# Router logits on four column groups, a new order in the shared stage, and a last stage inside the same block

## Chip, cores, metric

One NeuronCore of a Trainium2 chip runs the whole program. The metric is device microseconds of one execution. All data are fp32.

## What is computed

The reference is a small vision tower over 2048 tokens (S = 8 images of N = 256 tokens) of width D = 256:

```python
h = layernorm(patchify(x) @ Wtok) * gamma
h = h + attention(layernorm(h))        # 16 heads, running sums over the batch axis
h = h + moe(layernorm(h))              # router: xf @ Wg, top 2 of 8 experts; plus a shared expert of width 704
h = h + cosine_attention(layernorm(h)) # softmax over cosine similarities within one image
h = h + tanh(layernorm(h) @ weight @ aux_weight1 @ aux_weight2 + bias)
```

## The kernel before, in words

The work goes through four stages. The first three share one block of instructions per engine; the fourth has a block of its own, so that every engine meets a barrier between them.

**Attention** (`attention_stage`). Sixteen tiles of 128 rows, software-pipelined by hand over `ITER = range(-3, NT + 3)`: in one iteration k each engine runs pieces of tiles k+2 to k-3 in a fixed order. On TensorE (lines 503 to 559) iteration k has, among others, `x2_transpose(k-2)` (L377), `w_transpose(k)` (L464), `cw_transpose(k+1)` (L472), `router(k-2)` (L427) and `weights_of_values(k)` (L489). `router(t)` multiplies the 128 tokens of one tile (stationary operand, 128 columns) by the 8 columns of `wg` (moving operand), two products for D = 256. ScalarE then copies the 8 logits per token into `lg_all` (`move_logits`, L634). `weights_of_values` waits for `wT_ok`, ScalarE's copy of the transposed weights (L645), which starts when `w_transpose` is done. Gate and up products of the shared expert (`sh.gate`, `sh.up`, L981) fill the last iterations.

**Shared expert and routing** (`shared_stage`). Chunks n = 0 to 23 (four groups g of four tiles, six chunks j each; the sixth has 64 columns, and puts two halves of the tokens on two column groups, L986). Per chunk: gate and up on TensorE, silu on ScalarE (L1036), product on VectorE (L1051). After chunk j = 0 and j = 1 of a group, TensorE runs `down(g-1, 0)` and `down(g-1, 1)` (L1013, L1017); VectorE adds each result to `h2_all` (`add_shared`, L1057), and the next `down` waits for that. In between VectorE computes the routing: from all logits (`lg_ok`, L1084) the one-hot choices (L1085 to 1092), then TensorE's counts (`count_slots`, L972, after chunk 5), then the slots (L1121). GpSimd then issues 32 indirect DMAs of rows (L1148) and 32 of tags (L1155), and one load of the tags (L1159). SyncE's weight loads for the routed experts also wait for the last logits (L955).

**Routed experts** (`routed_stage`). NS = 39 tiles of 128 slots in a loop: gate (L114), up (L122), transposes (L130, L1263), down (L139); VectorE scales the result by the tag's weight (L1304), and GpSimd scatters it with an indirect DMA into `ys` (L1231). VectorE needs the tags before its second tile (L1297, `row_of`). The stage opens with `down(3, 0)`, `step(-2)`, `down(3, 1)`, then the steps from -1. At its end SyncE waits for all scatters and loads the two tables of image 0 (L1225).

**Last stage** (`final_stage`). Eight images, pipelined over `ITER = range(-2, S + 4)`. Each needs two tables of `ys` and its rows `h`: `ysum` is the sum of the tables, `hs` the sum with the rows. VectorE makes both for image 0 (`first_sums`, L1596, L1598), GpSimd for the others (`routed_sum` L1534, `row_sum` L1539); GpSimd also raises to powers (`roots`, L1550). Then VectorE's statistics (L1603 to 1618) and normalization (`norm3`, L1625), TensorE's transposes (L1371), row norms (`row_norms`, L1383: a full fp32 product with the identity), `dots` (L1392), VectorE's `similarities` (L1635), ScalarE's exponentials (L1469), `averages` (L1401), `residual4` (L1650), `stats4`, transposes, `outputs` (L1417), tanh, transposes back (L1426), and the sum that is stored (`finish`, L1671). TensorE's first work in the block, the product of two weight matrices (L1432), waits for the first `hs`.

VectorE's order in iteration k of the last stage is stats4(k-2), norm3(k+1), inverse_sums(k-1), stats3(k+2), similarities(k), finish(k-4), residual4(k-1); `first_sums` comes ahead of the loop. So similarities(0) stands behind norm3(1) and stats3(2).

Of the kernel before, what the change touches and what calls it, by code (L numbers as in the profile page):

```python
# [8 lines left out]
F32 = mybir.dt.float32  # L9
# [7 lines left out]
P = 128  # L17
S = 8
# [13 lines left out]
E = 8  # L32
R = N // P
# [12 lines left out]
ARENA = 22000  # L46
# [27 lines left out]
SharedStage = namedtuple("SharedStage", "weights store gate up down tensor silu scalar product vector gpsimd")  # L74
# [90 lines left out]
def attention_stage(nc, ctx, io, keep):  # L165
# [18 lines left out]
    wg = sb("wg", [P, KD, E])  # L184
# [44 lines left out]
    pY, pOT, pX1T, pLg = ps[:, 2048:2304], ps[:, 1536:1792], ps[:, 512:768], ps[:, 0:8]  # L229
# [62 lines left out]
    def tensor(pe, sh):  # L292
# [78 lines left out]
        def x2_transpose(t):  # L371
            ge(pe, s["x2_ok"], t + 1)
            ge(pe, s["lg_ok"], t)
            if t == 0:
                ge(pe, s["h0_ok"], 4)
# [127 lines left out]
        for k in ITER:  # L503
# [41 lines left out]
            if within(k - 2):  # L545
                router(k - 2)
# [14 lines left out]
    def scalar(act, sh):  # L561
# [70 lines left out]
        def move_logits(t):  # L632
            ge(act, s["lg_mm"], t + 1)
            nc.scalar.activation(lg_all[:, t, :], pLg, ACT.Copy).then_inc(s["lg_ok"], 1)  # L634
# [18 lines left out]
        for k in ITER:  # L653
# [27 lines left out]
            if within(k - 3):  # L681
                move_logits(k - 3)
# [213 lines left out]
def shared_stage(nc, ctx, io, keep):  # L896
# [57 lines left out]
    def weights(sp):  # L954
        sp.wait_ge(att["lg_ok"], NT)  # L955
# [47 lines left out]
    def down(pe, g, half):  # L1003

        if g == 0 and half == 0:
            pe.wait_ge(att["h2_ok"], NT)
            pe.wait_ge(att["lg_ok"], NT)
# [13 lines left out]
    def tensor(pe):  # L1021
        up(pe, LEAD)
        for n in range(LEAD + 1, UN):
# [3 lines left out]
            if n == LEAD + 1:  # L1027
                count_slots(pe)
# [9 lines left out]
    def scalar(act):  # L1038
        for n in range(LEAD, UN):
# [19 lines left out]
    def vector(dve):  # L1059
# [24 lines left out]
        dve.wait_ge(att["lg_ok"], NT)  # L1084
# [76 lines left out]
    return SharedStage(weights, store, gate, up, down, tensor, silu, scalar, product, vector, gpsimd)  # L1161


def load_image(sp, keep, t):

    sp.dma_start(keep["yin"][:, t % 4, 0], keep["yb"][0, t]).then_inc(keep["h_in"][t % 4], 16)
    sp.dma_start(keep["yin"][:, t % 4, 1], keep["yb"][1, t]).then_inc(keep["h_in"][t % 4], 16)
# [4 lines left out]
def routed_stage(nc, ctx, io, keep):  # L1172
# [33 lines left out]
    def sync(sp, store):  # L1206
# [18 lines left out]
        load_image(sp, keep, 0)  # L1225
# [11 lines left out]
    def tensor(pe, sh):  # L1237
        sh.down(pe, G - 1, 0)
# [30 lines left out]
        step(-2, 0, -1)  # L1269
        sh.down(pe, G - 1, 1)  # L1270
        run(pe, step, -1)
# [8 lines left out]
    def scalar(act):  # L1280
# [12 lines left out]
        nc.scalar.activation(keep["ut"][:], pU.rearrange("p (c d) -> p c d", c=KD), ACT.Copy)  # L1293

    def vector(dve):
        vector_h(nc, dve, u, 0, 0)
        dve.wait_ge(keep["tags_in"], 16)  # L1297
# [11 lines left out]
def final_stage(nc, ctx, io, keep):  # L1309


    def sb(name, shape, dt=F32):
        return ctx.enter_context(nc.sbuf_tensor(name, shape, dt))
# [33 lines left out]
    with nc.Block() as block:  # L1347

        @block.sync
        def _(sp):  # L1350
            for t in range(1, 4):
                load_image(sp, keep, t)
            for k in range(S + 4):
                if within(k + 4):
                    ge(sp, s["hs_ok"], k + 1)
                    load_image(sp, keep, k + 4)
                if within(k - 4):
                    ge(sp, s["ho_ok"], k - 3)
                    sp.dma_start(ob[k - 4], ho[:, k % 2]).then_inc(o_out[k % 2], 16)
            for par in range(2):  # L1360
                sp.wait_ge(o_out[par], 16 * (S // 2))

        @block.tensor
        def _(pe):
            mm, tr = nc.tensor.matmul, nc.tensor.transpose

            def transposes(out, src):

                for c in range(KD):
                    for r in range(R):  # L1370
                        last = tr(out[:, c * N + r * P:c * N + (r + 1) * P], src[:, r, c * P:(c + 1) * P], ident[:])  # L1371
                return last

            def x3_transpose(t):
                ge(pe, s["x3_ok"], t + 1)
                ge(pe, s["x3T_ok"], t)
                transposes(pT3, x3[:, t % 4]).then_inc(s["x3_tr"], 1)

            def row_norms(t):
                ge(pe, s["rr_ok"], t + 1)  # L1380
                ge(pe, s["row_ok"], t)
                for r in range(R):
                    last = mm(pRow[:, r * P:(r + 1) * P], rr[:, t % 4, 1, r:r + 1].broadcast_to([P, P]), ident[:],  # L1383
                              start=True, stop=True)
                last.then_inc(s["row_mm"], 1)

            def dots(t):
                ge(pe, s["x3T_ok"], t + 1)
                ge(pe, s["sim_ok"], t)
# [459 lines left out]
```

## Time and profile before

| | |
|---|---|
| median of 3 runs | 673.55 us (672.72 to 674.32) |
| the profiled execution: its own time | 673.27 us |
| its span in the profile | 671.5 us |
| TensorE matmul busy | 625.9 us, 93% |
| TensorE weight load busy | 453.3 us, 68% |
| VectorE, ScalarE, GpSimd busy | 51%, 40%, 33% |
| mean granted TensorE clock | 0.976 of full speed |

TensorE is busy nearly throughout in this profile, but its busy time is modelled, and an instruction's own length overlaps the next one's. So distances between the starts of two groups say more than their lengths. A timeline row has the start, the busy time, the engine, the line, the operation and its operands, the count of instructions in the group, and in brackets the idle time before it and what ended it.

### The profile page before, as it was taken

What the parts mean: (1) busy time and instruction counts of PE and PEld (TensorE: products, weight loads), DVE (VectorE), ACT (ScalarE), POOL (GpSimd) and SP (SyncE); (2) the same over time, 40 slices, a digit from 0 to 9 for tenths busy, and PEclk for the clock granted to TensorE, in tenths of its full rate; (3) what the DMA queues carried; (4) which work ended last, traced back from release to release, by engine and by line L of the source; (5) the groups of instructions that cost most, each with busy time, mean ns of one, the idle gap of its engine ahead of it and who ended that gap; (6) DMA issues with size and microseconds to landing.
All of it is one profiled execution on the core that took longest, in us unless ns stands there. A gap on an engine that the chain in (4) does not pass through costs nothing. (4 is left out here: it accounts for less than half of the span.)

```text
span 671.5 us, 16519 instructions
## 1 busy us (share of the span) xinstructions
PE 625.9 (93%) x6301; PEld 453.3 (68%) x6302; DVE 340.3 (51%) x708; ACT 268.7 (40%) x597; POOL 219.1 (33%) x272
## 2 busy tenths in 40 slices
PE   5898999999999999998999999999999999848996
PEld 3676777777777777655555556777777777626885
DVE  3376788888888888636211121222222222238964
ACT  1464555555555555531211110333223333204874
POOL 1022222222222222210777761122222222238931
PEclk9799999999999999999999999999999999966999
DMA  6116400000000000007932022111121112263002
GB/s 223 59 62 214 131 14 15 14 15 14 15 14 14 15 2 3 2 2 298 380 128 87 1 48 37 62 62 63 58 67 62 59 59 94 71 190 124 17 34 78
DMA packets 32449, 48.77 MB, mean 73 GB/s; under 512 B 5329, under 2 KB 28433, under 8 KB 32001
## 3 DMA queue, kind: packets, MB, share of 16 engines
q1 hardware_dynamic: 27136, 37.63, 16.9%
q0 software_dynamic: 4528, 9.39, 4.2%
q8 instruction: 46, 0.75, 0.5%
q10 hardware_dynamic: 720, 0.86, 0.4%
q14 instruction: 19, 0.15, 0.1%
HBM read 29.21 MB, written 18.68 MB: 71 GB/s over the span
## 5 line engine op out<-in xcount | busy, mean ns | idle before, releaser
L1231 POOL DMA_INDIRECT ys<-arena_all,row_of x39 | 37.4, 960 | 142.7 <-DVE arena_all L1304 141.0
L703 POOL TENSOR_TENSOR arena_all<-arena_all 128x1024 f32<-128x1024 f32 x16 | 37.8, 2361 | 107.4 <-ACT arena_all L622 107.4
L981 PE MATMUL ps<-x2T,ws_all 128*128 128x512 f32 x160 | 72.7, 600 | 0.0
L162 DVE TENSOR_TENSOR arena_all<-arena_all,ps 128x352 f32<-128x352 f32 x39 | 20.3, 522 | 87.8 <-PE ps L122 87.8
L697 POOL TENSOR_TENSOR arena_all<-arena_all 128x1 f32<-128x1 f32 x48 | 26.3, 548 | 104.5 <-DVE arena_all L758 104.5
L139 PE MATMUL ps<-arena_all 128*128 (+1 forms) x234 | 57.1, 380 | 0.7 <-ACT arena_all L153 0.7
L1051 DVE TENSOR_TENSOR sh_hT<-sh_sil,ps 128x512 f32<-128x512 f32 (+1 forms) x24 | 15.5, 644 | 77.8 <-PE ps L981 71.1
L114 PE MATMUL ps<-arena_all 128*128 x156 | 53.6, 466 | 0.6 <-ACT arena_all L1289 0.6
L146 ACT ACTIVATE arena_all<-ps 128x352 f32<-128x352 f32 x39 | 18.1, 463 | 86.7 <-PE ps L114 86.7
L122 PE MATMUL ps<-arena_all 128*128 x156 | 52.6, 460 | 0.0
L981 PEld LDWEIGHTS ps<-x2T,ws_all 128*128 128x128 f32 x160 | 29.1, 190 | 33.0 <-issue 32.9
L1036 ACT ACTIVATE sh_sil<-ps 128x512 f32<-128x512 f32 (+1 forms) x24 | 13.5, 562 | 87.2 <-PE ps L981 78.6
L139 PEld LDWEIGHTS ps<-arena_all 128*128 128x128 f32 (+1 forms) x234 | 41.6, 191 | 5.2 <-issue 1.0
L761 DVE TENSOR_TENSOR arena_all<-ps,arena_all 128x1024 f32<-128x1024 f32 x32 | 39.1, 1221 | 7.0 <-PE ps L489 7.0
L1013 PE MATMUL ps<-ws_all,sh_hT 128*128 128x256 f32 x160 | 36.2, 382 | 4.4 <-DVE h_all L1057 3.8
L1148 POOL DMA_INDIRECT xs<-x,slots x32 | 31.0, 968 | 27.1 <-DVE r_f L1121 17.6
L1304 DVE TENSOR_SCALAR arena_all<-ps,slot_tags 128x256 f32<-128x256 f32 x39 | 18.9, 484 | 39.8 <-PE ps L139 39.8
L1013 PEld LDWEIGHTS ps<-ws_all,sh_hT 128*128 128x128 f32 x160 | 30.0, 190 | 12.6 <-DVE sh_hT L1051 7.0
L443 PE MATMUL ps<-arena_all 128*128 128x256 f32 (+1 forms) x96 | 31.1, 447 | 7.3 <-DMA arena_all<-in_wtok 5.1
L114 PEld LDWEIGHTS ps<-arena_all 128*128 128x128 f32 x156 | 27.9, 189 | 13.8 <-issue 4.2
L333 PE MATMUL ps<-arena_all 128*128 128x128 f32 x256 | 35.4, 295 | 0.5 <-ACT arena_all L587 0.5
L333 PEld LDWEIGHTS ps<-arena_all 128*128 128x128 f32 x256 | 32.7, 207 | 2.1 <-ACT arena_all L587 0.9
(193 smaller groups left out, 1261.2 us busy)
## 6 DMA issues: line engine op xcount, KB each, us to landing
arena_all<-in_w SPq DMA_DIRECT2D x1, 5632.0 KB, 16.7
xs<-zeros_all SPq DMA_DIRECT2D x1, 4992.0 KB, 18.0
arena_all<-xs SPq DMA_DIRECT2D x39, 128.0 KB, 2.0
x2T<-ys SPq DMA_DIRECT2D x16, 256.0 KB, 3.5
arena_all<-in_x SPq DMA_DIRECT2D x16, 192.0 KB, 2.4
arena_all<-in_w SPq DMA_DIRECT2D x1, 3072.0 KB, 25.2
hb<-h_all SPq DMA_DIRECT2D x16, 128.0 KB, 3.3
x<-hb SPq DMA_DIRECT2D x8, 256.0 KB, 4.1
```

The costliest lines, as they stand in the source:

```text
L114: last = nc.tensor.matmul(u["gate"][par], u["xT"][:, par, c, :], w(c)[0], start=c == 0, stop=c == KD - 1)
L122: last = nc.tensor.matmul(u["up"][par], u["xT"][:, par, c, :], w(c)[1], start=c == 0, stop=c == KD - 1)
L139: last = nc.tensor.matmul(u["y"][par], u["hT"][0:HK[c], c, :], w3(c), start=c == 0, stop=c == KH - 1)
L333: last = mm(out[:, m * P:(m + 1) * P], wt[:, c, m * P:(m + 1) * P], x1T[:, c, :], start=c == 0, stop=c == KD - 1)
L443: last = mm(pTok, xt[0:FK[c], t % 2, c, :], wtok[0:FK[c], c, :], start=c == 0, stop=c == KF - 1)
L697: nc.gpsimd.tensor_tensor(r[:], ve[:], mhalf[:], ALU.pow).then_inc(s[f"r{n}_ok"], 1)
L703: nc.gpsimd.tensor_tensor(w[:, :, :].rearrange("p j c -> p (j c)"), ex[:], rn[:], ALU.mult)\
L761: v.tensor_tensor(dst, src.rearrange("p (j n) -> p j n", n=HB), mask64[:, :].unsqueeze(1).broadcast_to([P, H, HB]), ALU.mult).then_inc(don ...
L981: last = nc.tensor.matmul(out, ws12[:, c, cols], x2T_all[:, GT * g:GT * (g + 1), c, :], start=c == 0, stop=c == KD - 1)
L1013: nc.tensor.matmul(pY[a], hT[:, (g * (FULL + 1) + j) % RING, i * P:(i + 1) * P], ws3[:, j, :], start=j == 0, stop=False)
L1148: nc.gpsimd.indirect_dma_start(out=keep["xs"], out_offset=bass.IndirectOffsetOnAxis(ap=slots[:, t, n:n + 1], axis=0), in_=x2_all[:, t, :], ...
L1231: nc.gpsimd.indirect_dma_start(out=keep["ys"], out_offset=bass.IndirectOffsetOnAxis(ap=row_of[:, k:k + 1], axis=0), in_=yo[:, k % 2, :], i ...
```

## The change

1. **Router.** `wg` is padded from 8 to 32 columns (`EP = 32`). For a group of four tiles the roles are swapped: `wg` is stationary (32 columns), the tokens move (128 columns), and tile i of the group writes partitions 32i to 32i+31. ScalarE copies this 128x128 result to `lgT`, TensorE transposes it, and ScalarE copies 8 of each 32 columns to `lg_all`. `router(g)` stands in iterations k = 5, 9, 13, 17, `logit_transpose(g)` in k = 6, 10, 14, 18. Waits on `lg_ok` count to 2G = 8 rather than 16. `x2_transpose` now waits for `x2T_ok` and `h0_ok` itself.
2. **Shared stage.** `up(4)` goes ahead of the last logit transpose, `count_slots` comes after chunk 6 rather than 5, `add_shared` stands ahead of `product` in VectorE's order, and the opening of the routed stage is `step(-2)`, `down(3,0)`, `step(-1)`, `down(3,1)`.
3. **Last stage.** It joins the block (no barrier; its buffers are cut from the arena). SyncE loads one table of image 0 and at once images 1 to 3; ScalarE's queue loads the other table. VectorE makes the sums of image 1 too, and GpSimd starts with image 2. `row_norms` uses `transpose` in place of the product.

```diff
-        def router(t):
-            ge(pe, s["x2T_ok"], t + 1)
-            ge(pe, s["h0_ok"], min(t + 5, NT))
+        def router(g):
+            ge(pe, s["x2T_ok"], GT * (g + 1))
+            ge(pe, s["h0_ok"], min(GT * g + 8, NT))
             for c in range(KD):
-                last = mm(pLg, x2T_all[:, t, c, :], wg[:, c, :], start=c == 0, stop=c == KD - 1)
+                for i in range(GT):
+                    last = mm(pLg[EP * i:EP * (i + 1), :], wg[:, c, :], x2T_all[:, GT * g + i, c, :],
+                              start=c == 0, stop=c == KD - 1)
             last.then_inc(s["lg_mm"], 1)
+
+        def logit_transpose(g):
+            ge(pe, s["lg_ok"], 2 * g + 1)
+            ge(pe, s["h0_ok"], min(GT * g + 9, NT))
+            tr(pLg, lgT[:], ident[:]).then_inc(s["lg_mm"], 1)
...
-            if within(k - 2):
-                router(k - 2)
+            if within(k - 2) and (k - 2) % GT == GT - 1:
+                router((k - 2) // GT)
+            if k == NT + 2:
+                sh.up(pe, 4)
+            if within(k - 6) and (k - 6) % GT == 0:
+                logit_transpose((k - 6) // GT)
...
-            if n == LEAD + 1:
+            if n == LEAD + 2:
                 count_slots(pe)
...
+        add_shared(dve, 0, 0)
         product(dve, LEAD + 3)
-        add_shared(dve, 0, 0)
...
         for n in range(LEAD + 4, UN):
             g, j = chunk(n)
-            product(dve, n)
             if g > 0 and 0 < j < 3:
                 add_shared(dve, g - 1, j - 1)
-        for half in range(2):
-            add_shared(dve, G - 1, half)
+            product(dve, n)
+        add_shared(dve, G - 1, 0)
...
-        load_image(sp, keep, 0)
+        load_table(sp, keep, 0, 0)
+        for t in range(1, 4):
+            load_image(sp, keep, t)
...
-        sh.down(pe, G - 1, 0)
...
         step(-2, 0, -1)
+        sh.down(pe, G - 1, 0)
+        step(-1, 1, -1)
         sh.down(pe, G - 1, 1)
-        run(pe, step, -1)
+        run(pe, step, 0)
...
+        for par in range(2):
+            act.wait_ge(y_out[par], 16 * ((NS + 1 - par) // 2))
+        load_table(act, keep, 0, 1)
...
             for r in range(R):
-                last = mm(pRow[:, r * P:(r + 1) * P], rr[:, t % 4, 1, r:r + 1].broadcast_to([P, P]), ident[:],
-                          start=True, stop=True)
+                last = tr(pRow[:, r * P:(r + 1) * P], rr[:, t % 4, 1, r:r + 1].broadcast_to([P, P]), ident[:])
...
-            ge(pool, s["x3_ok"], t - 1)
+            ge(pool, s["x3_ok"], max(t - 1, 2))
...
-        first_sums()
+        early_sums(0)
         for k in ITER:
+            if k == -1:
+                early_sums(1)
             if within(k - 2):
                 stats4(k - 2)
...
-        with ExitStack() as stage:
-            final_stage(nc, stage, io, keep)
```

## Rows read from the trace of the kernel before

**Rows 1.** Last stage, one stretch: length; busy PE, PEld, DVE, ACT, POOL; clock; DMA.

```profile
617.14:660.00 42.86, 42.86 (x240) 37.98 (x240) 34.80 (x119) 33.49 (x84) 23.84 (x51) 1.00 0.08 29
```

**Rows 2.** Waits of TensorE: total us, times, longest.

```profile
PE ps L1432 <- DVE hs L1598: 9.4, 1, 9.4
...
PE ps L1013 <- DVE h_all L1057: 3.8, 4, 1.2
...
PE ps L326 <- issue: 2.1, 1, 2.1
...
PE ps L972 <- DVE r_oneh L1092: 1.9, 1, 1.9
...
PE ps L114 <- ACT arena_all L1289: 0.6, 1, 0.6
PE ps L1013 <- DVE sh_hT L1051: 0.5, 1, 0.5
```

**Rows 3.** Timeline of TensorE in iteration 1 (no router) and iteration 2.

```profile
56.34 1.04 PE L464 MATMUL ps<-ident,arena_all 128*128 128x128 f32 x8
...
58.49 1.16 PE L489 MATMUL ps<-arena_all 64*64 64x64 f32 x64 [0.24 <-ACT arena_all L645]
...
76.51 1.04 PE L464 MATMUL ps<-ident,arena_all 128*128 128x128 f32 x8
...
78.26 0.51 PE L427 MATMUL ps<-arena_all,x2T 128*128 128x8 f32 x4
78.70 1.16 PE L489 MATMUL ps<-arena_all 64*64 64x64 f32 x64
```

**Rows 4.** Instruction groups: count, busy us, mean ns of one, idle before.

```profile
L395 PE MATMUL ps<-arena_all 32*64 32x128 f32 x512 | 21.3, 278 | 1.7 <-ACT arena_all L604 0.3
...
L986 PE MATMUL ps<-x2T,ws_all 128*64 128x256 f32 x64 | 7.8, 385 | 0.0
...
L981 PE MATMUL ps<-x2T,ws_all 128*128 128x512 f32 x160 | 72.7, 600 | 0.0
```

**Rows 5.** Timeline from the last router to the first down, TensorE and VectorE.

```profile
305.49 0.51 PE L427 MATMUL ps<-arena_all,x2T 128*128 128x8 f32 x4
...
315.51 4.48 PE L1013 MATMUL ps<-ws_all,sh_hT 128*128 128x256 f32 x20
...
306.31 0.28 DVE L1085 COPY r_lga<-lg_all 128x128 f32<-128x128 f32 x1 [1.87 <-ACT lg_all L634]
```

**Rows 6.** The tags: timeline of their load and first use; us to landing.

```profile
403.23 2.08 POOL L1159 DMA_DIRECT2D slot_tags<-tagged  x1 [2.94 <-DMA tagged<-tags,slots]
...
419.55 0.18 DVE L1298 CAST row_of<-slot_tags 128x39 int32<-128x39 f32 x1
...
slot_tags<-tagged POOLq DMA_DIRECT2D x1, 39.0 KB, 6.5
```

**Rows 7.** Last stage: timeline rows, and one stretch as in the first group.

```profile
586.89 0.36 SPq L1166 DMA_DIRECT2D x2T<-ys  x1
...
588.00:589.00 1.00, 0.00 (x0) 0.00 (x0) 0.00 (x0) 0.00 (x0) 0.00 (x0) 0.54 0.64 215
...
593.30 0.69 DVE L1596 TENSOR_TENSOR ysum<-x2T 128x512 f32<-128x512 f32 x1 [9.11 <-PEq L1731]
...
596.91 1.05 POOL L1550 TENSOR_TENSOR rr<-pw,L_powers 128x4 f32<-128x4 f32 x1
...
598.00 0.74 DVE L1625 TENSOR_SCALAR x<-hs,mv,rr 128x256 f32<-128x256 f32 x2 [1.61 <-POOL rr L1550]
...
604.85 1.67 DVE L1625 TENSOR_SCALAR x<-hs,mv,rr 128x256 f32<-128x256 f32 x2 [1.46 <-POOL rr L1550]
...
609.33 3.75 PE L1392 MATMUL ps<-x3T 128*128 128x256 f32 x8 [0.80 <-DVE sim L1635]
...
616.05 0.88 DVE L1650 SCALAR_TENSOR_TENSOR h<-ps,rs,xh 128x256 f32<-128x256 f32 x2 [1.43 <-PE ps L1401]
...
646.90 0.61 PE L1383 MATMUL ps<-ident,rr 128*128 128x128 f32 x4
```

More of the change, by code:

```diff
@@ L32 @@
 E = 8
+EP = 32
 R = N // P
@@ L45 @@
 LEAD = 4
-ARENA = 22000
+ARENA = 22200
 RING = 8
@@ L73 @@
 SimpleStage = namedtuple("SimpleStage", "sync tensor scalar gpsimd vector")
-SharedStage = namedtuple("SharedStage", "weights store gate up down tensor silu scalar product vector gpsimd")
+SharedStage = namedtuple("SharedStage", "weights store gate up down tensor silu scalar product add_shared vector gpsimd")
 class Carver:
@@ L183, in attention_stage @@
     bo = sb("bo", [P, D])
-    wg = sb("wg", [P, KD, E])
+    wg = sb("wg", [P, KD, EP])
+    lgT = sb("lgT", [P, P])
     ident, mask = keep["ident"], keep["mask"]
@@ L680, in scalar @@
                 move_x1T(k + 1)
-            if within(k - 3):
-                move_logits(k - 3)
+            if within(k - 3) and (k - 3) % GT == GT - 1:
+                move_lgT((k - 3) // GT)
+            if within(k - 7) and (k - 7) % GT == 0:
+                move_logits((k - 7) // GT)
+            if k == NT + 2:
+                sh.silu(act, 4)
+                move_logits(G - 1)
             if k == NT:
@@ L1038, in scalar @@
     def scalar(act):
-        for n in range(LEAD, UN):
+        for n in range(LEAD + 1, UN):
             silu(act, n)
@@ L1159, in gpsimd, with load_table @@
         pool.dma_start(keep["slot_tags"][:], keep["tagged"].rearrange("(j p) c -> p j c", p=P)).then_inc(keep["tags_in"], 16)
-    return SharedStage(weights, store, gate, up, down, tensor, silu, scalar, product, vector, gpsimd)
+    return SharedStage(weights, store, gate, up, down, tensor, silu, scalar, product, add_shared, vector, gpsimd)
+def load_table(eng, keep, t, n):
+    eng.dma_start(keep["yin"][:, t % 4, n], keep["yb"][n, t]).then_inc(keep["h_in"][t % 4], 16)
 def load_image(sp, keep, t):
-    sp.dma_start(keep["yin"][:, t % 4, 0], keep["yb"][0, t]).then_inc(keep["h_in"][t % 4], 16)
-    sp.dma_start(keep["yin"][:, t % 4, 1], keep["yb"][1, t]).then_inc(keep["h_in"][t % 4], 16)
+    for n in range(TOP):
+        load_table(sp, keep, t, n)
     if t >= 4:
@@ L1309, in final_stage @@
 def final_stage(nc, ctx, io, keep):
-    def sb(name, shape, dt=F32):
-        return ctx.enter_context(nc.sbuf_tensor(name, shape, dt))
+    sb = Carver(keep["arena"])
     def sem(name):
@@ L1430, in _ @@
             for m in range(KD):
                 for c in range(KD):
[L1432 removed]
+                    last = mm(pY[:, m * N:(m + 1) * N], wc[:, c, m * P:(m + 1) * P], x4T[:, c, :],
                               start=c == 0, stop=c == KD - 1)
[L1434 to L1449 removed]
@@ new lines, in outputs, with th_transpose @@
+            last.then_inc(s["y_mm"], 1)
+        def th_transpose(t):
+            ge(pe, s["th_ok"], t + 1)
+            ge(pe, s["ho_ok"], t)
+            for r in range(R):
+                for m in range(KD):
+                    last = tr(pT5[:, r * D + m * P:r * D + (m + 1) * P], thT[:, m, r * P:(r + 1) * P], ident[:])
+            last.then_inc(s["th_tr"], 1)
+        pe.wait_ge(keep["ut_ok"], 1)
+        pe.wait_ge(s["hs_ok"], 1)
+        for m in range(KD):
+            for c in range(KD):
+                last = mm(pW[:, m * D:(m + 1) * D], keep["ut"][:, c, m * P:(m + 1) * P], keep["l1a2"][:, c, :],
+                          start=c == 0, stop=c == KD - 1)
@@ L1730, in build @@
             ro = routed_stage(nc, stage, io, keep)
+            fi = final_stage(nc, stage, io, keep)
             with nc.Block() as block:
```

603 lines of the change are left out of this document (296 added, 307 removed).

## Prediction

> **What bounds the kernel now.** I read the busy shares first: TensorE 93%, no other engine over 51%. Then stretches of the timeline: in the last stage, from 617 us to 660 us, TensorE is busy in all 42.86 us at full clock [rows 1]. So TensorE's order is the path, and what counts is where it waits. The list of its waits is short [rows 2]: 9.4 us at the border of the last stage, four times behind `add_shared` (3.8 us in all, so three of 1.2 and one of 0.2), 1.9 us for the one-hot choices, 0.5 and 0.6 us at the opening of the routed stage. Last I looked for work of TensorE that covers a wait of another kind, since its removal brings nothing. The router is such work [rows 3].
>
> **The change part by part.** The sum is made against the profiled execution, 673.27 us (span 671.5 us, and 1.8 us around it), which lies 0.28 us under the median of 673.55 us.
>
> *Router in steady state.* `weights_of_values` (L489) waits for ScalarE's copy of `w_transpose`'s result. From the start of L464 to the start of L489 it is 58.49 - 56.34 = 2.15 us without a router and 78.70 - 76.51 = 2.19 us with one; without one TensorE stands idle for 0.24 us [rows 3]. So a router, 0.44 us to the next start, costs 0.04 us where it stands and the rest lies beside ScalarE's copy. Of 13 routers in iterations 2 to 14, ten go: 0.4 us won. Three become `router(g)`: 8 products, 16 instructions of 128 moving columns. No row has this shape. At eight tiles of 32x64 an instruction of 128 columns costs 21.3 / 512 = 42 ns; on two column groups one of 256 columns costs 7.8 / 64 = 122 ns, so 61 ns for 128 columns [rows 4]. That is 0.67 to 0.98 us; I take 0.8 us. The room beside the copy is 0.40 us, so 0.4 us each, less the 0.04 of before: 1.1 us lost. Below, four groups could give half of 61 ns, 0.5 us each, and nearly no loss. Above, with no overlap of the groups an instruction of 128 columns takes what two overlapped halves take for 256, 122 ns, and a router 1.95 us. The logit transposes (one instruction each, in iterations 6, 10, 14) fit in the room. The waits that `x2_transpose` gets name VectorE's and ScalarE's work of an iteration earlier: nothing. ScalarE loses 16 small copies and gets 8; it has room. **Net: 0.7 us lost** (0.2 won to 4.2 lost).
>
> The trace has column groups beside each other [rows 4]. The Trainium skill, page TensorEngine Tiling (Array Packing), section Key Properties, says that a change of the tiling mode drains TensorE, which speaks against this edit: a `router(g)` stands between full-array transposes and 64x64 products and adds one such change. The trace shows no idle row between L464's full array and L489's 64x64 tiles but ScalarE's wait. By the page the router would lose somewhat more, by the row no more than my 0.8 us holds.
>
> *Tail of the attention, routing.* Iterations 15 and 16 have shared chunks between, so routers 13 and 14 are not covered: 0.8 us won. `router(3)` costs 0.4 us more, its transpose 0.2 us. The logits are final only behind `up(4)`, 4 instructions of 72.7 / 160 = 0.45 us [rows 4], 1.8 us: with 0.4 + 0.2 - 0.8 VectorE's first copy (306.31 us) comes 1.6 us later [rows 5]. The one-hot choices, at about 311.4 us (315.51 less chunk 6's 8 x 0.45 us and 0.5 us of counts), come at 313.0 us. TensorE, which arrived there 1.9 us early [rows 2], now has chunk 6 (3.6 us) ahead and arrives at 309.5 - 0.2 + 3.6 = 312.9 us: the wait is covered. The first `down` needs the product of chunk 5, which VectorE makes right behind the choices: about 314.1 us in place of 315.51 us [rows 5]. **1.4 us won.** If the chain is 2 us slower than this, nothing is won.
>
> *Adds ahead of products.* `down(g-1, 1)` found the add behind a product that needed the chunk just computed. Now the add comes while TensorE computes that chunk. **Three waits of 1.2 us, 3.6 us won** [rows 2]. The product is not delayed: its chunk ends 3.6 us later than the add can start. SyncE's loads of the experts' weights, queued behind the last logits, start 1.6 us later too, with some 100 us until their use: nothing.
>
> *Opening of the routed stage.* `step(-2)` goes ahead of `down(3,0)` and covers part of the 0.5 us; `step(-1)` between the downs covers the 0.2 us and the 0.6 us [rows 2]. **1.0 us won** (0.7 to 1.3). Late next would be the tags: their load is issued at 403.23 us, lands 6.5 us later at 409.7 us, and is first used at 419.55 us [rows 6]: 9.8 us of slack, of which 6.0 us go to TensorE's gain and under 1 us to later slots. About 3 us stay.
>
> *Border.* SyncE issues image 0's first table at 586.89 us; the first sum starts at 593.30 us, when the new block has begun [rows 7]. The data flowed before: 0.2 MB in the us from 588 [rows 7], so the 0.5 MB were there at about 590.0 us. With the second table on ScalarE's queue it starts 0.4 us earlier, and images 1 to 3 share the DMAs: first sum at 589.8 us. What stands behind the new wait on ScalarE's queue, the copy of image 0's transposes, is needed only after the first norm: nothing. **3.5 us won** (2.3 to 4.3). TensorE still waits over 5 us, and the clock is down from 588 us on [rows 7], so its first product is as slow as before.
>
> *Start of the last stage*, relative to the first sum. Before: norm of image 0 at 4.7 us, of image 1 at 11.55 us, dots(1) at 16.0 us, residual4(0) at 22.75 us [rows 7]. Now VectorE makes image 1's sums (2 x 0.7 us) in the 1.6 us in which it waited for GpSimd's power. From the first sum's end to the norm of image 0 it was 4.7 - 1.4 = 3.3 us; the same work for image 1 puts its norm at 5.4 + 3.3 = 8.7 us. But GpSimd's power stands beside these sums, and VectorE's norm of image 1 took 1.67 us in place of 0.74 us beside a GpSimd sum [rows 7]: two-input work may wait. At worst sums and power go one after the other, 1.2 us; I take that, 9.9 us. The Trainium skill, page SBUF — State Buffer, section "SBUF: two separate sides", has the port pair of VectorE and GpSimd as an exclusive lock, also for a VectorE instruction with two SBUF inputs against a GpSimd one that reads SBUF; by that the 1.2 us are due, by the row alone they are likely. Then image 2's sum on GpSimd, its statistics and similarities(0), 4.9 us (before 4.5, with the sum started sooner): dots(1) at 14.8 us. TensorE is idle for about 3 us before it, and I expect half clock again, where 8 products took 3.75 us rather than 8 x 0.22. So from there to residual4(0) 6 us, before 6.7: **2.0 us won** (0.5 to 4.5, the upper with clock up and no lock). From there on VectorE, then TensorE, set the pace as before. Row norms: 0.44 us for 4 instructions [rows 7] become 2: 0.22 us for each of some 5 images in the full stretch, **1.0 us won**.
>
> *Sum:* -0.7 + 1.4 + 3.6 + 1.0 + 3.5 + 2.0 + 1.0 = 11.8 us; 673.27 - 11.8 = 661.5, and 661.6 against the median.
>
> **Rivals.**
> - *The column groups don't overlap.* For it: no row has 128x32 tiles. Against: 122 ns for 256 columns on two groups. Three covered routers lose 3.5 us more, `router(3)` 1.2 us: 666.3 us. Chance 0.10.
> - *The last stage starts well:* clock up at dots(1), no lock, landing early: 2.5 us + 0.8 us more: 658.3 us. For it: idle time is near 3 us and the clock fell 2.7 us into the 9.4 us wait (it began at 593.30 + 1.4 - 9.4 = 585.3) [rows 2, 7]. Chance 0.14.
> - *The tags become the bound.* If the slots come 5 us later than reckoned, 2 us stay lost: 663.6 us. Against: 3 us of slack by sum. Chance 0.04.
> - *Slower: code fetch behind bulk loads.* Without the barrier the engines reach the last stage's code while SyncE's loads fill the DMAs. Once TensorE stood 2.1 us with nothing to wait for but its instructions [rows 2]. A stall in the last stage's first iterations costs 2.1 us, and up to 2 us more by the lower clock (3.75 us for 8 products in place of 1.8 us). From three such stalls on the path on, 12.3 us, the gain is gone; with four it is 661.6 + 16.4 = 678 us. Against: one such wait in the whole trace. Chance 0.03.
> - *The parts do nothing*, because a wait that I took as covered moves: 673 us. Chance 0.03.
>
> **How the numbers follow.** The forecast has 0.66. The range takes in the first two rivals and the bounds of the border and the start: 657.0 to 667.0 us. A difference under 0.2% (1.3 us) could not be told from no change. Faster by more than that 0.94, same 0.03, slower 0.03.
>
> **What would show it.** L489 idle about 0.25 us in iterations without a router; a `router(g)` of 0.8 us to the next start; no wait of L972 and none of 1.2 us before L1013; the down of group 0 about 1.4 us earlier; first sum 3 us after the table's issue; GpSimd's power and VectorE's sums of image 1 one behind the other; dots(1) 14 to 15 us after the first sum at clock 0.50; an 11 us shorter stretch from there to the end would contradict me, since TensorE's steady work falls by 1 us only. A wait for the tags or for instructions in the last stage would make the sum wrong.

## The result, and the profile after

The changed kernel takes **665.51 us** (median of 4 runs, 664.20 to 666.41) beside 673.14 us for the kernel before (672.72 to 674.32, 4 runs): a ratio of **0.9879, 95% interval 0.9859 to 0.9899**. The profiled execution took 665.27 us, its span 663.5 us (before 671.5 us), with a mean granted clock of 0.982 (0.976). The forecast was 661.6 us, the range 657 to 667 us: the time lies inside, but 8.0 us were won where the sum had 11.8 us.

Waits of TensorE in the changed kernel that bear on the change, as [rows 2] has them for the kernel before (total us, times, longest):

```profile
PE ps L1459 <- DVE arena_all L1621: 7.6, 1, 7.6
...
PE ps L1290 <- DMA arena_all<-xs: 1.3, 1, 1.3
...
PE ps L140 <- issue: 0.3, 1, 0.3
```

The three waits of 1.2 us behind `add_shared`, that for the one-hot choices and that of 0.6 us in the opening are gone. Two rows are new: a wait for a DMA (L1290, the transposes of a tile of `xs`) and one of 0.3 us that the profile calls `issue`: it shows nothing that the engine waited for. To see where 8 us went I set the starts of the same instruction in both traces beside each other:

| from here on | before | after | ahead by | won since the row above | forecast |
|---|---|---|---|---|---|
| first `down` of the shared stage | 315.51 | 314.70 | 0.81 | 0.8 | 0.7 |
| sixth `down`, ahead of the opening | 387.40 | 382.43 | 4.97 | 4.2 | 3.6 |
| gate of tile 1, routed stage | 419.85 | 413.32 | 6.53 | 1.6 | 1.0 |
| its `down` of tile 0 (L140) | 422.86 | 418.32 | 4.54 | **-2.0** | 0 |
| the product behind the routed loop (L1276, now L1305) | 583.51 | 581.00 | 2.51 | **-2.0** | 0 |
| first sum of the last stage | 593.30 | 588.92 | 4.38 | 1.9 | 3.5 |
| `residual4` of image 0 | 616.05 | 608.82 | 7.23 | 2.85 | 2.0 |
| end (span) | 671.5 | 663.5 | 8.0 | 0.8 | 1.0 |

The forecasts add up to 11.8 us. What stands ahead of the attention's steady part moves by more than 2 us from run to run (TensorE's transposes of iteration 0, L473, start at 39.1 to 41.6 us in the changed kernels), so below, distances inside a stage are compared, not places from the start. The first row of the table holds such a shift: from the second `w_transpose` to the first `down` it is 259.17 us before (315.51 - 56.34) and 258.04 us after (314.70 - 56.66), so the change won 1.1 us there and not 0.8 us.

TensorE's timeline in an iteration with a grouped router, in one with a logit transpose, and at the end of the attention:

```profile
127.04 1.04 PE L481 MATMUL ps<-ident,arena_all 128*128 128x128 f32 x8
128.00 0.64 PE L430 MATMUL ps<-x2T,arena_all 128*32 128x128 f32 x16
128.58 1.16 PE L498 MATMUL ps<-arena_all 64*64 64x64 f32 x64
...
143.71 1.04 PE L481 MATMUL ps<-ident,arena_all 128*128 128x128 f32 x8
144.58 0.27 PE L437 MATMUL ps<-ident,arena_all 128*128 128x128 f32 x1
144.99 1.16 PE L498 MATMUL ps<-arena_all 64*64 64x64 f32 x64
...
313.78 0.46 PE L995 MATMUL ps<-r_oneh,strict_all 128*128 128x128 f32 x2
...
314.70 4.55 PE L1036 MATMUL ps<-ws_all,sh_hT 128*128 128x256 f32 x20 [0.24 <-DVE sh_hT L1073]
```

The column groups do overlap: 16 instructions of 128 columns in 0.58 us to the next start, 36 ns each. The iteration with a router takes 1.54 us from L481 to L498 (128.58 - 127.04), one with a logit transpose 1.28 us: the transpose is hidden. No wait stands ahead of the counts (L995), where 1.9 us stood [rows 2].

The opening of the routed stage, TensorE in the kernel before, then TensorE and SyncE's queue in the changed one:

```profile
419.85 1.45 PE L114 MATMUL ps<-arena_all 128*128 x4 [0.56 <-ACT arena_all L1289]
...
422.86 1.46 PE L139 MATMUL ps<-arena_all 128*128 x6
```

```profile
413.32 1.45 PE L115 MATMUL ps<-arena_all 128*128 x4
...
417.56 0.44 PE L1290 MATMUL ps<-ident,arena_all 128*128 128x128 f32 x2 [1.27 <-DMA arena_all<-xs]
418.32 1.56 PE L140 MATMUL ps<-arena_all 128*128 x6 [0.33 <-issue]
419.72 1.35 PE L115 MATMUL ps<-arena_all 128*128 x4
...
406.15 8.89 SPq L989 DMA_DIRECT2D hb<-h_all  x4
415.08 3.44 SPq L1236 DMA_DIRECT2D arena_all<-xs  x3
```

From gate 1 to the `down` of tile 0 it was 3.01 us and is 5.00 us. From gate 1 to gate 2 it is 6.40 us (419.72 - 413.32) where the tiles behind take 4.2 to 4.3 us. The third tile of `xs` is issued at 415.08 us, behind the last four stores, which wait for the additions of the last group of the shared stage.

The border and the start of the last stage (queues, VectorE, GpSimd, TensorE in turn):

```profile
584.40 6.83 SPq L1187 DMA_DIRECT2D x2T<-ys  x9
...
588.92 0.69 DVE L1619 TENSOR_TENSOR arena_all<-x2T 128x512 f32<-128x512 f32 x1 [7.24 <-DMA x2T<-ys]
...
591.92 0.69 DVE L1619 TENSOR_TENSOR arena_all<-x2T 128x512 f32<-128x512 f32 x1
592.65 0.69 DVE L1621 TENSOR_TENSOR arena_all<-x,arena_all 128x512 f32<-128x512 f32 x1
...
592.80 1.46 POOL L1575 TENSOR_TENSOR arena_all<-arena_all 128x4 f32<-128x4 f32 x1
...
594.29 0.73 DVE L1648 TENSOR_SCALAR arena_all<-arena_all 128x256 f32<-128x256 f32 x2 [0.95 <-POOL arena_all L1575]
598.26 0.73 DVE L1648 TENSOR_SCALAR arena_all<-arena_all 128x256 f32<-128x256 f32 x2 [1.45 <-POOL arena_all L1575]
...
603.60 1.97 PE L1418 MATMUL ps<-arena_all 128*128 128x256 f32 x8 [3.15 <-DVE arena_all L1658]
...
608.82 0.87 DVE L1673 SCALAR_TENSOR_TENSOR arena_all<-ps,arena_all 128x256 f32<-128x256 f32 x2
```

The first sum starts 4.5 us after its table's issue. Image 0's normalisation comes 5.4 us after the first sum (before 4.7 us), image 1's 9.3 us (11.55 us), the second `dots` 14.7 us (16.0 us), `residual4` of image 0 19.9 us (22.75 us) [rows 7].

### The profile page after: what moved, and what is told of

Its sections match the earlier page's. It is cut to its first block, busy times and chain, and to the rows that moved or that the text cites. A ratio compares the mean times of both kernels' runs of the same rounds, so it can differ in the third digit from the quotient of the medians.

```text
span 663.5 us, 16479 instructions
## 1 busy us (share of the span) xinstructions
PE 622.2 (94%) x6289; PEld 444.7 (67%) x6290; DVE 341.8 (52%) x710; ACT 268.7 (41%) x589; POOL 216.9 (33%) x270
## 4 chain that ended last, share of the span: by engine, by line
PE 85%; DVE 6%; ACT 3%; DMA 2%; issue 2%; POOL 1%; SPq 0%; ACTq 0%; POOLq 0%; DVEq 0%
PE ps L1004 10%; PE ps L140 7%; PE ps L115 7%; PE ps L123 7%; PE ps L1036 5%; PE ps L335 5%; PE ps L305 5%; PE ps L452 5%; PE ps L412 3%; PE ps L397 3%; PE ps L498 3%; PE ps L357 2%; PE ps L369 2%; PE ps L463 2%; PE ps L328 2%; PE ps L473 2%
## 5 line engine op out<-in xcount | busy, mean ns | idle before, releaser
L140 PE MATMUL ps<-arena_all 128*128 (+1 forms) x234 | 57.2, 380 | 1.1 <-ACT arena_all L154 0.7
L140 PEld LDWEIGHTS ps<-arena_all 128*128 128x128 f32 (+1 forms) x234 | 41.6, 191 | 5.8 <-issue 1.5
L784 DVE TENSOR_TENSOR arena_all<-ps,arena_all 128x1024 f32<-128x1024 f32 x32 | 39.1, 1221 | 6.7 <-PE ps L498 6.5
```

The lines of the kernel that those rows point to most:

```text
L140: last = nc.tensor.matmul(u["y"][par], u["hT"][0:HK[c], c, :], w3(c), start=c == 0, stop=c == KH - 1)
L784: v.tensor_tensor(dst, src.rearrange("p (j n) -> p j n", n=HB), mask64[:, :].unsqueeze(1).broadcast_to([P, H, HB]), ALU.mult).then_inc(don ...
```

## The experiments

Twelve further kernels ran, in four groups, each group with the kernel before in it (medians 673.65 to 674.12 us). "Changed" is the kernel above, 0.9879.

| run | median us (range, runs) | ratio to before, 95% interval |
|---|---|---|
| sp_order | 663.98 (663.23 to 666.14, 5) | 0.9862, 0.9838 to 0.9886 |
| hold_loads | 667.82 (666.01 to 668.48, 6) | 0.9909, 0.9888 to 0.9930 |
| old_router | 665.52 (663.27 to 666.38, 5) | 0.9881, 0.9859 to 0.9902 |
| pad8 | 664.56 (663.43 to 666.36, 4) | 0.9874, 0.9847 to 0.9901 |
| adds_behind | 670.43 (669.48 to 671.61, 6) | 0.9950, 0.9935 to 0.9965 |
| sum1_gpsimd | 668.15 (666.56 to 668.39, 5) | 0.9910, 0.9896 to 0.9925 |
| row_product | 666.69 (665.62 to 669.18, 6) | 0.9892, 0.9874 to 0.9911 |
| before_pad8 | 673.93 (672.49 to 675.26, 10) | 0.9997, 0.9986 to 1.0007 |
| sp_hold_two | 663.55 (661.79 to 664.85, 4) | 0.9854, 0.9836 to 0.9871 |
| sp_pad16 | 662.14 (660.38 to 662.90, 4) | 0.9821, 0.9800 to 0.9843 |
| sp_pad40 | 661.38 (659.11 to 662.51, 4) | 0.9810, 0.9783 to 0.9836 |
| combined | 661.75 (660.75 to 662.88, 5) | 0.9821, 0.9804 to 0.9838 |

**The third xs load ahead of the last stores (sp_order).**

```diff
-        for k in range(-2, 0):
+        for k in range(-2, 1):
             step(k, k % 2, k // 2)
         for n in range(NT - GT, NT):
             store(sp, n)
-        run(sp, step, 0)
+        run(sp, step, 1)
```

> SyncE loads the third tile of the routed stage (its step 0) ahead of the last four stores of h, rather than behind them. Theory 1: in the changed kernel that load stood behind stores that wait for the last add_shared, so TensorE waited 1.3 us for it and its step 0 came 2.0 us late; then the wait goes, the down of tile 0 (418.3 us) comes 1.6 to 2.0 us earlier, and the kernel is 1.6 to 2.0 us faster than the changed one: about 663.7 us. Rival: the load would have been late anyway, since it needs the buffer that the first transposes free; then the wait stays within 0.3 us of 1.3 us and the time is unchanged. The period of the routed loop, 4.31 us a tile, stays by both, unless it depends on something else than theory 3 says.

```profile
400.41 0.33 SPq L1236 DMA_DIRECT2D arena_all<-xs  x1
...
413.42 1.45 PE L115 MATMUL ps<-arena_all 128*128 x4
...
417.74 1.35 PE L115 MATMUL ps<-arena_all 128*128 x4
```

The load is issued at 400.41 us, the DMA wait and the 0.33 us behind it are gone, and gate 2 comes 4.32 us after gate 1 in place of 6.40 us. That settles the first lost 2 us. The whole is 1.5 us below the changed kernel by the medians; the intervals of the two ratios overlap, so it is the trace that shows this, not the times.

**All loads of images 1 to 3 held until image 0 is in (hold_loads).** `sp.wait_ge(keep["h_in"][0], 48)` ahead of the loop over images 1 to 3.

> SyncE holds back the loads of images 1 to 3 until image 0 has landed. Theory 2: in the changed kernel the first sum came 4.5 us after the issue of the tables (584.40 to 588.92 us) because the second table, on ScalarE's queue, shared the DMA engines with six tables behind the first; then with the loads held the first sum comes 3.0 to 3.4 us after the issue, 1.1 to 1.5 us sooner. Images 1 to 3 then land about 3 us later than now; image 1 is needed 3 us after the first sum, so up to 1 us may be lost again there: 0 to 1.5 us faster than the changed kernel. Rival: 4.5 us is what such a load takes on ScalarE's queue whatever else runs; then the first sum stays 4.3 to 4.7 us after the issue and the kernel becomes slower by what image 1 comes late, 1 to 3 us.

Stretches of one us each behind the tables' issue, first of the changed kernel, then of this one (from and to, length; busy PE, PEld, DVE, ACT, POOL; clock; DMA share; GB/s):

```profile
588.00:589.00 1.00, 0.00 (x0) 0.00 (x0) 0.08 (x1) 0.00 (x0) 0.00 (x0) 0.50 1.07 375
```

```profile
588.00:589.00 1.00, 0.00 (x0) 0.00 (x0) 0.00 (x0) 0.00 (x0) 0.00 (x0) 0.50 1.00 349
589.00:590.00 1.00, 0.00 (x0) 0.00 (x0) 0.39 (x1) 0.00 (x0) 0.00 (x0) 0.50 0.08 28
```

Alone, image 0's two tables are through by 589 us and the sum starts 3.5 us after their issue (586.08 to 589.61 us); beside the others the DMAs stay full and it takes 4.5 us (3.8 to 4.5 us in the nine changed kernels without a hold). So 1.0 us is the price of sharing in that trace, and 3.5 us belong to the transfer itself. The whole is 2.3 us slower by the medians, where I had expected 0 to 1.5 us faster: image 1 is waited for (0.26 us ahead of its sum, which comes 3.34 us after the first one in place of 3.00 us), and from the second `dots`, whose 8 products take 3.75 us here and 1.97 us in the changed kernel, to the third it is 7.7 us in place of 5.45 us.

**The routers of before (old_router).** `router`, the copies of the logits and the wait of `x2_transpose` as in the kernel before, the rest of the change kept.

> The router of before (one per tile, eight columns moving, a copy of eight logits), all else as in the changed kernel, up(4) still in the last iteration. Theory: covered by ScalarE's copy, the old router cost 0.04 us in each iteration, while each of the three grouped ones costs 0.2 to 0.3 us; so the attention stage gets 0.3 to 0.6 us shorter up to the last iterations, the uncovered routers of iterations 15 and 16 cost 0.8 us again, the last one 0.2 us less, and the logits are final about 2.3 us sooner in the tail, which takes the 0.2 us of waits at the first down away: the kernel within 0.6 us of the changed one, sign open. Rival: the grouped router is a gain of its own; then this kernel is slower than the changed one by 1 us or more.

The times are equal. The trace tells more: from the second start of `w_transpose` to `weights_of_values` of iteration 13 it is 203.24 us here, 203.27 us in the kernel before and 203.84 us in the changed one, so the grouped routers lose 0.6 us in the attention. They lose another 0.2 us up to the first `down` (53.99 us from there, 54.20 us in the changed kernel, 55.90 us before). What the tail won, 1.9 us, thus comes from the new order of the shared stage, none of it from the routers. The wait of 1.9 us for the one-hot choices points at chunk 6 ahead of the counts; no run puts that edit back alone. A loss of 0.8 us by the rows is smaller than the medians can tell.

**Eight satisfied waits ahead of the routed loop (pad8, and before_pad8 on the kernel before).**

```diff
+        for _ in range(8):
+            pe.wait_ge(keep["w_in"], 32)
         step(-2, 0, -1)
```

> Eight more waits, all satisfied, in TensorE's order ahead of the opening of the routed stage. Theory 3: the routed loop went from 8.49 to 8.62 us for two tiles because the place of its code moved (how the branch back finds its instructions), and nothing in the body changed; then a shift of the code by eight instructions changes the period, to anywhere between 8.4 and 8.7 us for two tiles, 17 times over: up to 2.3 us faster. Rival: the period follows from a state that the changed opening leaves behind (a phase between the engines or the load queue); then it stays at 8.62 us and the time is that of the changed kernel plus 0.3 us or less.

> The kernel before with eight more waits, all of them satisfied at once, on TensorE ahead of the routed loop, so that the loop's instructions stand elsewhere in the engine's code and nothing else differs. My theory (the loop's period depends on where its code stands: 8.49 us for two tiles in the kernel before, 8.62 in the changed one, 8.58 in the changed one with eight waits, the extra always behind the loop's jump and in the gate products behind it): the period leaves 8.49 us, by up to 0.13 us, and so the whole moves by 0 to 2 us upwards, 673 to 675.5 us. Rival (the period belongs to what the changed kernel does in its loop, such as the waits that its new order leaves): the period stays at 8.49 us within 0.01.

Two tiles of the loop, the mean over 24 tiles of its steady part, take 8.49 us in the kernel before and 8.62 us in the changed one, though TensorE's instructions and their waits are the same, one by one, in both loops. With eight waits ahead it is 8.58 us in the changed kernel, while the kernel before stays at 8.49 us. So the first run spoke for the place of the code and the second did not: my expectation there missed, or eight is too little to leave a good place. The next two runs were made for this.

**Sixteen and forty waits, on sp_order (sp_pad16, sp_pad40).** The edit above with 16 and 40 in place of 8. sp_hold_two, further down, ran in the same group without such waits.

> The first of these runs (third xs load ahead of the last four stores) with sixteen more waits, satisfied at once, on TensorE ahead of the routed stage: the loop's instructions, the same ones in every kernel here, stand 16 further on in the engine's code. My theory (the place of the code sets what the loop's jump costs; the kernel before was not moved by eight, the changed one was, from 8.62 to 8.58 us for two tiles): a third value of the period, between 8.49 and 8.62 us. Rival (the place does nothing, the eight waits moved the period by chance): 8.61 to 8.63 us.

> As the run before it, with forty waits in place of sixteen. My theory: again another period, 8.49 to 8.62 us, and if it is 8.5 then the whole is 1.5 to 2 us below the run without waits, 662 to 662.5 us. Rival: 8.61 to 8.63 us and no gain, 663.9 to 664.5 us.

TensorE across the loop's jump, the changed kernel and then sp_pad16:

```profile
491.26 1.46 PE L140 MATMUL ps<-arena_all 128*128 x6
492.65 1.45 PE L115 MATMUL ps<-arena_all 128*128 x4
493.94 0.49 PE L131 MATMUL ps<-ident,arena_all 128*128 128x128 f32 x3
...
495.67 1.46 PE L140 MATMUL ps<-arena_all 128*128 x6
496.97 1.35 PE L115 MATMUL ps<-arena_all 128*128 x4
498.15 0.49 PE L131 MATMUL ps<-ident,arena_all 128*128 128x128 f32 x3
```

```profile
498.37 1.46 PE L140 MATMUL ps<-arena_all 128*128 x6
499.67 1.41 PE L115 MATMUL ps<-arena_all 128*128 x4
500.91 0.49 PE L131 MATMUL ps<-ident,arena_all 128*128 128x128 f32 x3
...
502.64 1.46 PE L140 MATMUL ps<-arena_all 128*128 x6
503.95 1.35 PE L115 MATMUL ps<-arena_all 128*128 x4
505.13 0.49 PE L131 MATMUL ps<-ident,arena_all 128*128 128x128 f32 x3
```

In the changed kernel the gate behind the jump starts 1.39 us after the `down` (492.65 - 491.26) and the next row 1.29 us after it, where the other half of the body has 1.30 us and 1.18 us: 0.20 us a round. In sp_pad16 the two are 1.30 us and 1.24 us: 0.06 us a round. Both runs, with 16 and with 40, have 8.49 us for two tiles, and from gate 1 to the loop's last product (L1305) 163.86 us and 163.84 us, against 165.92 us without waits (sp_order) and 163.66 us in the kernel before. sp_hold_two, beside them, has 8.62 us. The edit adds nothing to the loop, so what is left to explain the second lost 2 us is the place of the loop's code: 16 or 40 more instructions ahead of it give them back. Why the place matters no run shows. A rival is that the waits let TensorE reach its loop a little later (0.46 us of idle time ahead of L1290 with 40 waits, none with 16); no run takes the two apart, but that both have the same period speaks against it. Both expectations had another period than any seen so far, and both runs came back to that of the kernel before. The whole falls to 0.982 and 0.981 of before, from 0.986; the interval with 40 waits lies clear of that of sp_order, the one with 16 overlaps it.

**The additions behind their products again (adds_behind).**

```diff
-        add_shared(dve, 0, 0)
         product(dve, LEAD + 3)
+        add_shared(dve, 0, 0)
...
-            if g > 0 and 0 < j < 3:
-                add_shared(dve, g - 1, j - 1)
             product(dve, n)
+            if g > 0 and 0 < j < 3:
+                add_shared(dve, g - 1, j - 1)
```

> The changed kernel with one edit: each of the four additions of the shared stage that fall between products stands behind its product again. My theory (three waits of 1.2 us ahead of the down products are what this order removed; in the changed kernel's trace the downs of the fourth half-group came 4.2 us further ahead of the old ones than the first down did): the three waits are back with 1.1 to 1.3 us each, the steps from the first down to the last ahead of the opening grow by 3.6 to 4.2 us, and the whole takes 669.1 to 669.7 us. Rival (the additions hardly mattered and the gain came from the earlier routers and the opening): under 1 us slower than the changed kernel, 665.5 to 666.5 us.

```profile
PE ps L1036 <- DVE h_all L1079: 3.6, 3, 1.2
...
324.43 1.75 PE L1036 MATMUL ps<-ws_all,sh_hT 128*128 128x256 f32 x7 [1.20 <-DVE h_all L1079]
```

The waits are back, three of 1.2 us. From the first `down` to the second it is 10.03 us (324.43 - 314.40) in place of 8.66 us: such a wait costs 1.37 us, 0.17 us more than its idle row shows. From the first `down` to the sixth 71.98 us in place of 67.73 us: 4.25 us. The whole is 4.9 us slower by the medians, a ratio of 0.9950 against 0.9879, and 4.2 us by the two profiled executions. This is the largest single part of the gain, and the rival is out.

**Image 1's sums on GpSimd again (sum1_gpsimd).**

```diff
+            if k + 2 == 1:
+                routed_sum(1)
-            if 2 <= k + 2 < S:
+            if 1 <= k + 2 < S:
                 row_sum(k + 2)
...
-            if k == -1:
-                early_sums(1)
```

> The changed kernel with one edit: the two sums of image 1 are on GpSimd again, behind the power of image 0, as in the kernel before. My theory (the 2.85 us that the start of the last stage gained come from image 1's sums on VectorE, which finish 4 us earlier, less 0.4 us that GpSimd's power takes longer beside them): the power of image 0 is back at 1.05 us and its normalisation starts 0.4 us sooner after the first sum, but image 1's starts about 3 us later, and the whole is 2 to 3 us slower than the changed kernel, 667.5 to 668.5 us. Rival (the start gained from image 0 alone, the rest is hidden): 665.0 to 665.7 us.

```profile
592.15 1.05 POOL L1575 TENSOR_TENSOR arena_all<-arena_all 128x4 f32<-128x4 f32 x1
...
593.24 0.74 DVE L1650 TENSOR_SCALAR arena_all<-arena_all 128x256 f32<-128x256 f32 x2 [1.60 <-POOL arena_all L1575]
...
599.95 1.67 DVE L1650 TENSOR_SCALAR arena_all<-arena_all 128x256 f32<-128x256 f32 x2 [1.45 <-POOL arena_all L1575]
...
604.43 3.75 PE L1418 MATMUL ps<-arena_all 128*128 128x256 f32 x8 [1.23 <-DVE arena_all L1660]
```

Against its first sum (588.55 us) image 0's normalisation is back at 4.7 us, image 1's at 11.4 us, the second `dots` at 15.9 us (14.7 us in the changed kernel), `residual4` of image 0 at 21.6 us (19.9 us). The whole is 2.6 us slower by the medians. So the sums on VectorE are worth 1.7 us of the 2.85 us at the start. The other 1.15 us (22.75 - 21.6) stand in TensorE's clock behind the second `dots`. `averages` of image 0, before and then here:

```profile
612.88 3.14 PE L1401 MATMUL ps<-x,pr 128*128 128x256 f32 x8
```

```profile
607.98 2.12 PE L1427 MATMUL ps<-arena_all 128*128 128x256 f32 x8
```

The same 8 products take 1.02 us less, at a granted clock of 0.89 here (607.98 to 610.14 us) beside 0.60 (612.88 to 616.05 us), and `residual4` follows their end in both. Why the clock came back earlier has no run of its own.

**The norm rows as a product again (row_product).** `mm(..., start=True, stop=True)` for `tr(...)` in `row_norms`.

> The changed kernel with one edit: the rows of norms are made by a product with the identity again instead of a transpose. My theory (what lies on TensorE in the last stage's steady part is on the path, and the product takes about 60 ns an image longer): the part from the fourth residual of image 0 to the end grows by 0.7 to 1.0 us, the whole takes 666.2 to 666.5 us. Rival (another engine bounds the stage, the row's price is hidden): 665.4 to 665.6 us.

```profile
634.76 1.89 PE L1418 MATMUL ps<-arena_all 128*128 128x256 f32 x8
639.09 0.38 PE L1410 MATMUL ps<-ident,arena_all 128*128 128x128 f32 x2
641.47 1.89 PE L1418 MATMUL ps<-arena_all 128*128 128x256 f32 x8
```

```profile
636.31 1.89 PE L1419 MATMUL ps<-arena_all 128*128 128x256 f32 x8
640.63 0.61 PE L1410 MATMUL ps<-ident,arena_all 128*128 128x128 f32 x4
643.25 1.89 PE L1419 MATMUL ps<-arena_all 128*128 128x256 f32 x8
```

Changed kernel first, then this one: an image takes 6.71 us and 6.94 us between its `dots`, 0.23 us apart (the sum had 0.22 us, my expectation of this run spoke of 60 ns). The whole is 1.2 us slower by the medians, 0.9 us by the ratios (0.0013 of 674 us), with intervals that overlap: as expected by the rows, too small to be settled by the times.

**Only images 2 and 3 held, on sp_order (sp_hold_two), and the three edits together (combined).** The wait of hold_loads stands inside the loop, for `t == 2`; combined adds the forty waits.

> Two edits on the changed kernel: SyncE issues the third xs load ahead of the last four stores, as in the first of these runs, and the loads of images 2 and 3 (not those of image 1) wait until image 0 is in. My theory (the first sum starts about 1 us late because image 0's tables share the DMA engines with images 1 to 3; when all three were held, 1 us was won there and more was lost behind, as image 1 came late): first sum 3.5 to 3.8 us after its table's issue instead of 4.0 to 4.5, no DMA wait ahead of image 1's sum, the second dots 5.5 to 6.5 us after the first, the whole 0.3 to 0.8 us below the first of these runs, 663.2 to 663.7 us. Rival (the time from issue to landing belongs to the transfer, or what is won ahead of the first sum is given back to TensorE's half clock behind it): 663.8 to 664.5 us.

> The changed kernel with three edits: the third xs load ahead of the last four stores, the loads of images 2 and 3 held until image 0 is in, and forty satisfied waits on TensorE ahead of the routed stage. My theory (the three act at different places and add up): two tiles of the loop take 8.50 to 8.52 us, the first sum starts 3.6 us after its table's issue, and the whole takes 660.8 to 661.4 us, a ratio to the kernel before of 0.980 to 0.982. Rival (what the hold wins is lost to TensorE's half clock behind it): 661.4 to 662 us.

sp_hold_two has the first sum 3.6 us after its table's issue (581.04 to 584.67 us), but combined, with the same edit, 3.9 us (581.46 to 585.40 us), which is no less than kernels without a hold have. sp_hold_two came out at the time that my theory gave, though its second `dots` came 7.2 us behind the first and not 5.5 to 6.5 us; combined came out at its rival's time, and the ratios, 0.9854 beside 0.9862, and 0.9821 beside 0.9810, show no gain from the hold. Against the 3.5 us of hold_loads, sharing costs the first sum 0.3 to 1.0 us, run by run, and no hold turned that into a shorter whole. The lowest median is that of sp_order with forty waits, **0.981 of the kernel before** and 4.1 us below the changed kernel; sp_pad16 and combined, both 0.982, can't be told from it.

## Why the prediction was right or wrong

*Right, by row and by run.* The additions: three waits gone, 4.2 us won for 3.6; the step was mis-sized by what a wait costs beyond its idle row. Tail and routing: no wait for the counts, 1.7 us won (55.90 against 54.20 us) for 1.4; with the attention's loss that is 1.1 us at the first `down` for 0.7, of which the table shows 0.8. The grouped router takes 0.58 us in place of 0.8, each product 36 ns, and a router-free iteration shows 0.24 us of idle time. Still the attention loses the forecast 0.6 to 0.7 us: the rows L481 to L498 grew by 0.27 us three times, and the iterations whose covered router went gave 0.03 us each back (16.41 us in place of 16.44 us). Norm rows: 0.8 us for 1.0.

*Wrong: "Opening of the routed stage ... 1.0 us won".* TensorE's rows were read rightly and won 1.6 us, but with TensorE earlier what was late next was no longer the tags: it was SyncE's third load of `xs`, which its queue holds behind four stores that wait for VectorE. I had named the tags alone. With the load moved ahead of the stores the 2.0 us were there.

*Wrong: the routed loop, costed at nothing.* Its instructions did not change and it lost 2.0 us, since it stands elsewhere in TensorE's code. The rival of code fetch failed as it was put: no stall stood in the last stage. The nearest to it is this price, 0.13 us for every two tiles, 17 rounds of the loop; that it is a fetch no run shows. The Trainium skill, page Advanced Engine Details and Errata, section ISA Cache, gives TensorE 128 KB for instructions, in lines of 16 KB or 256 instructions; a loop's price might hang on where it stands against the edge of such a line. The runs show that moving the code changes the period (8.62, 8.58, 8.49 us); that an edge is the reason, and why there are more than two values (old_router has 8.60 us), no run shows.

*Wrong in size: "Border ... 3.5 us won", measured 1.9.* The barrier went, as said, and issue followed TensorE's end in both (3.38 us behind L1276 before, 3.40 us behind L1305 after). But I took the landing from 0.2 MB in one us and put the first sum 2.9 us behind the issue; alone it is 3.5 us, and beside images 1 to 3, 3.8 to 4.5 us.

*Start of the last stage, 2.85 us for 2.0: the mechanism right, two terms mis-sized.* The second `dots` came at 14.7 us as forecast (14.8), by two errors that cancel. VectorE's sums kept their 0.69 us each, and GpSimd's two steps beside them took 0.52 us (L1569) and 1.46 us (L1575) in place of 0.24 and 1.05 us: image 0 was normalised 0.7 us later (5.37 for 4.70 us) where I had taken 1.2 us, and image 1 at 9.3 us rather than 9.9. Against that, from this norm to the second `dots` it took 5.3 us for 4.9. The Trainium skill's page SBUF — State Buffer, section "SBUF: two separate sides", by which GpSimd and a VectorE instruction with two SBUF inputs exclude each other, is borne out in one direction: the power ended 0.92 us after the sum that was under way when it started, in the changed kernel (594.26 and 593.34 us) as in hold_loads (594.56 and 593.64 us). In the other direction a sum of GpSimd did hold up VectorE's normalisation (1.67 us in place of 0.74 us [rows 7]), but its power did not hold up a sum: in hold_loads one that started at 593.68 us, while the power ran, still took 0.69 us, though by the page it would be blocked. The rest of the surplus lies behind the second `dots`, 5.2 us to `residual4` for 6. I had expected half clock there, and these products ran at full clock (1.97 us, after 3.15 us of idle time); but sp_pad40, with 3.48 us for them, has 5.25 us. What changed is the clock of `averages` behind them, 1.89 us in both for 3.14 us before. Of the rival "starts well" the clock came true, the missing lock in part, and the early landing failed.

*The other rivals.* Column groups in series: refuted, 36 ns. The tags: no wait for them in any trace. The parts doing nothing: refuted by adds_behind alone. The misses are -1.4 (opening with the late load), -2.0 (loop), -1.6 (border); the hits above the forecast +0.1, +0.6 and +0.85, the norm rows -0.2: in all -3.8 us with the digits left out here, which is 8.0 against 11.8. That the time still lies inside the range is in part luck: neither the late load nor the loop, 4 us together, was in any bound, and the upper end had its room from the column groups, which did overlap, and the border.

## What to carry to other kernels

When an engine is brought forward, look in every queue that feeds it for the entry that stands behind something slow, not only at the one buffer whose slack was reckoned. Work that is merely reordered ahead of a consumer can be worth more than a faster instruction: two lines in VectorE's order gave half of the gain, the new router none. And in a hot hardware loop compare the period before and after even where its body is untouched.

## What the runs showed of the hardware

- The same loop on TensorE, by the place of its code: 8.49 us (before, before with 8 waits, sp_order with 16 and with 40), 8.58, 8.60 and 8.62 us for two tiles. The extra lies at the jump and in the gate products behind it; its reason stays open.
- Changing from the full array to four column groups: L481 to L430 takes 0.96 us where L481 to the next full-array row takes 0.87 us, so it costs 0.09 us here. The Trainium skill, page TensorEngine Tiling (Array Packing), section Key Properties, has such a change drain the engine; the trace shows no idle row, and whether the 0.09 us is a drain no run separates.
- The granted clock after a wait differs between like runs. The second `dots` ran at full clock after 3.15 us of idle time (changed kernel, 1.97 us, granted clock 1.00), but took 3.60 us after 3.68 us (sp_order, 0.54) and 3.48 us after 2.62 us (sp_pad40, 0.55). `residual4` of image 0 still came 19.9 to 20.1 us after the first sum in all three; where the products took 3.75 us after 3.68 us (adds_behind, sp_hold_two) it came at 20.6 and 20.8 us.
- GpSimd's power of 128x4 that starts beside a two-input sum of VectorE takes 1.35 to 1.46 us in place of 1.05 us and ends 0.92 us after that sum; the sum keeps its 0.69 us.
- The 16 DMA engines moved up to 375 GB/s while images 0 to 3 were loaded together, at a DMA share of 1.07.
